# Two of twelve gate and up products placed at the end of the half slot before

## The chip, the cores and the metric

The kernel runs on one core of one Trainium2 chip. The metric is device time of one launch in microseconds, the median of several runs. One execution was also recorded by the hardware profiler; all rows below come from that one.

## The reference

One transformer layer over 8 batches of 512 tokens with 256 features, all in fp32, inputs drawn at random. Attention has 32 query heads and 8 key heads of 8 features each; the feed-forward part has 1024 hidden features and keeps the two largest of every four.

```python
q, k, v = x @ Wq.T, x @ Wk.T, x @ Wv.T          # heads of 8; rope on q and k
attn = softmax(einsum('bhqd,bhkd->bhqk', q, k) * 8 ** -0.5)
x = layernorm(x + merge(einsum('bhqk,bhkd->bhqd', attn, v)) @ Wo.T)
h = silu(x @ w_gate) * (x @ w_up)
h = keep_two_largest_of_four(h)
x = layernorm(x + h @ w_down)
```

## The kernel before

The program is written out by hand, engine by engine, with semaphores between the engines; each engine carries out its instructions in the order in which they stand. An outer loop of steps runs over the batches (-1 to 8). A step is software-pipelined: it holds the attention of one batch (stage B), the projections of the next ones (Z, A, M) and the rest of the batch before (F). A step has 32 slots of two halves each.

What every half slot of a step with a real batch holds on TensorE is a burst (`burst`): two matmuls of key scores into the one pair of banks `ps_s` (`key_scores`, L562) and two of max scores into the three banks `ps_m` (`max_scores`, L548), from which VectorE takes row maxima (L874). The key scores wait until ScalarE's exponential of the half slot before (L749, `ps_s` to `prob`) is done. In the second half the values follow, four products with `prob` into `ps_o` (`values`, L578; the profile shows eight records). In named half slots, a fixed table (`MB_USES`) puts transposes or the qkv projection on a side bank `mb`, ahead of the values.

The feed-forward part is worked off in units, half a batch (256 tokens) each. A unit has 8 pieces f of 128 hidden features, one in a slot: relative slots 6 to 13 of the unit (`GU_AT` = 6), which are slots 26 to 31 and 0, 1 for a unit of the first half, and slots 10 to 17 of the next step for the second. In the first half of such a slot, behind the burst, TensorE makes twelve products (`gate_up`, L667 to L669): for gate (columns 0 to 255 of the bank `ma`) and then for up (columns 256 to 511) two chunks of features in three products each, high and rest parts of a split into fp32r. ScalarE then takes the tanh of gate (L812), and in the second half VectorE, between that half's two row maxima, makes gate (L910) and hid (L913) from the bank. Hid's end counts up the semaphore `ma_read`, for which the next slot's `gate_up` waits, since `ma` is one bank. ScalarE's magnitude (L819) reads hid. From slot 17 of the unit on, `down` (L679) adds the second projection into the same bank.

The order on TensorE in a slot with gate and up is: first half: burst, wait for `ma_read`, twelve products, side work; second half: burst, side work, values of the slot before. VectorE's order in the second half is: row maximum, gate, hid, row maximum.

Of the kernel before, what the change touches and what calls it, by code (L numbers as in the profile page):

```python
# [38 lines left out]
KC = D // P  # L39
QK = (H + KV) * HD  # L40
QKV = QK + KV * HD
SLOTS = 32
# [12 lines left out]
HALF = S // 2  # L55
# [9 lines left out]
GU_AT = 6  # L65
# [18 lines left out]

FILL_START, FILL_QKV, FILL_WAIT, FILL_MAX, FILL_KEY = 20, 16, 56, 5, 6

QKV_SLOTS = [slot for (slot, _), name, _ in MB_USES if name.startswith("qkv")]

LAG = {"Z": 2, "A": 1, "M": 1, "B": 0, "F": -1}
# [18 lines left out]
def key_tile(slot, i):  # L108

    eight = slot // 4 % 4  # L110
    return 2 * eight + i % 2, i // 2, slot % 4, slot // 16


class Batch:
# [21 lines left out]
    @property  # L136
    def index(self):
        return self.count(1, 0)


def mb_uses(step, slot, half):

    for at, name, stage in MB_USES:
        if step.first == -1 and stage == "Z":
            at = (at[0] + 3, at[1])
        if at == (slot, half):
            yield name, stage
# [42 lines left out]
def units(step, slot):  # L190

    last, this = step.plus(-1), step
    for unit, at in ((Unit(last, 0), slot + SLOTS - WINDOW[0]), (Unit(last, 1), slot - WINDOW[1]),
                     (Unit(this, 0), slot - WINDOW[0])):
        if unit.real:
            yield unit, at
# [4 lines left out]
def ma_count(unit, name):  # L201

    at = {"wo": 0, "dn": 11}[name] if name in ("wo", "dn") else 2 + int(name[2:])
    v = unit.count(10, at)

    return v if unit.batch.r is not None else min(max(v, 1), 20 * B)


def ma_free(unit, name):

    v = ma_count(unit, name) - 1
    return v if unit.batch.r is not None else max(v, 0)


def steps():

    for it in range(-1, B + 1):
        yield Batch(it)


def layer_kernel(nc, x, xT, wqkv, wo, wg, wu, wd, ident, cos, sin, out):
    nc.disable_value_cache = True
    with ExitStack() as ctx:
        def sb(name, shape, dt=F32):
            return ctx.enter_context(nc.sbuf_tensor(name, shape, dt))

        def ps(name, shape, dt=F32):
            return ctx.enter_context(nc.psum_tensor(name, shape, dt))

        def sem(name):  # L230
            return ctx.enter_context(nc.semaphore(name))
# [6 lines left out]
        wgu_sb = sb("wgu_sb", [P, 2, 2, KC, 8, P], F32R)  # L238
# [35 lines left out]
        feat_high = sb("feat_high", [P, KC, HALF], F32R)  # L274
        feat_rest = sb("feat_rest", [P, KC, HALF], F32R)
# [22 lines left out]
        ma = ps("ma", [P, 512])  # L298
# [25 lines left out]
        ma_filled, ma_read = sem("ma_filled"), sem("ma_read")  # L324
# [205 lines left out]
        def _(pe):  # L530
            def fill(count):

                for _ in range(count):
                    nc.tensor.matmul(ma[:, 0:HALF], filler[:, 0:P], filler[:, P:P + HALF], start=True, stop=True)  # L534
# [33 lines left out]
            def values(b, quad):  # L568

                if quad == 0:  # L570
                    pe.wait_ge(v_built, b.count(1, 1))
                if quad % 8 == 0:
                    pe.wait_ge(oT_copied, b.count(4, quad // 8))
                pe.wait_ge(exp_done, b.count(HALVES, 2 * quad + 2))
                for i in range(4):
                    g, pair, kt, hf = key_tile(quad, i)
                    at = 2 * (i % 2) + pair
                    mm = nc.tensor.matmul(ps_o[32 * at:32 * at + 32, :], v_aug[b.parity][:, kt, g, :],  # L578
                                          prob[:, (4 * quad + i) % 8, :], start=(quad % 8 == 0), stop=(quad % 8 == 7))
                mm.then_inc(pv_done, 1)  # L580
# [65 lines left out]
            def project(step, unit):  # L646

                pe.wait_ge(weights_in, 16 * 4)
                pe.wait_ge(ma_read, ma_free(unit, "wo"))
                pe.wait_ge(mb_read, mb_count(step, f"oT{unit.half}"))  # L650
                for t in range(2):
                    for kc in range(KC):
                        mm = nc.tensor.matmul(ma[:, t * D:(t + 1) * D], attn_T[:, kc, t * P:(t + 1) * P],  # L653
                                              wo_sb[:, kc, :], start=(kc == 0), stop=(kc == KC - 1))
                mm.then_inc(ma_filled, 1)

            def gate_up(step, unit, f):

                pe.wait_ge(ma_read, ma_free(unit, f"gu{f}"))
                if f == 0:  # L660
                    pe.wait_ge(rest_made, unit.count(1, 1))
                    pe.wait_ge(weights_split, 2)
                for r in range(2):
                    out_ = ma[:, r * HALF:(r + 1) * HALF]
                    for kc in range(KC):
                        w_high, w_rest = wgu_sb[:, 0, r, kc, f, :], wgu_sb[:, 1, r, kc, f, :]
                        nc.tensor.matmul(out_, w_high, feat_rest[:, kc, :], start=(kc == 0), stop=False)  # L667
                        nc.tensor.matmul(out_, w_rest, feat_high[:, kc, :], start=False, stop=False)  # L668
                        mm = nc.tensor.matmul(out_, w_high, feat_high[:, kc, :], start=False, stop=(kc == KC - 1))  # L669
                mm.then_inc(ma_filled, 1)  # L670

            def down(unit, k):

# [10 lines left out]
            def burst(step, slot, half):  # L684


                bM, bB = step.plus(LAG["M"]), step.plus(LAG["B"])
                for i in (2 * half, 2 * half + 1):
                    if bB.real:
                        key_scores(step, slot, i)  # L690
                    if slot < SLOTS - LEAD and bB.real:
                        max_scores(bB, 4 * (slot + LEAD) + i)
                    if slot >= SLOTS - LEAD and bM.real:
                        max_scores(bM, 4 * (slot + LEAD - SLOTS) + i)

            for step in steps():
                bB, bF = step.plus(LAG["B"]), step.plus(LAG["F"])
                first = step.r is None and step.first == -1
                if first:
                    for tt in range(TT):  # L700
                        side_mb(step.plus(tt // 2 - 1), f"qkv{tt}", step.plus(1))
                    fill(FILL_QKV)
                for slot in range(SLOTS):
                    if first and slot == SLOTS - LEAD:
                        fill(FILL_WAIT)
                    for half in range(2):
                        burst(step, slot, half)
                        if first and slot >= SLOTS - LEAD:
                            fill(FILL_MAX)
                        if bB.first == 0 and half == 0 and not bF.real and slot not in QKV_SLOTS and slot < WINDOW[0] + GU_AT:  # L710

                            if slot > WINDOW[0]:
                                pe.wait_ge(ma_read, ma_count(Unit(bB, 0), "wo"))
                            if slot != WINDOW[0] + WO_AT:
                                fill(FILL_KEY)
                        for unit, at in units(step, slot):
                            if half == 0 and at == WO_AT:
                                project(step, unit)
                            if half == 0 and GU_AT <= at < GU_AT + 8:
                                gate_up(step, unit, at - GU_AT)  # L720
                            if half == 0 and DN_AT <= at < DN_AT + 5:
                                for k in range(DN_FROM[at - DN_AT], DN_FROM[at - DN_AT + 1]):
                                    down(unit, k)
                        for name, stage in mb_uses(step, slot, half):
                            b = step.plus(LAG[stage])
                            if b.real and not (first and stage == "A" and name.startswith("qkv")):
                                side_mb(step, name, b)
                        if half == 1 and slot == 0 and bF.real:
                            values(bF, SLOTS - 1)
                        if half == 1 and slot > 0 and bB.real:  # L730
                            values(bB, slot - 1)


        @block.scalar
# [438 lines left out]
```

## Time and profile before

| | us |
|---|---|
| median of 3 runs (lowest to highest) | 1140.83 (1137.77 to 1142.81) |
| the profiled execution | 1138.68 |
| its span, first to last instruction | 1136.9 |
| busy: TensorE matmuls, VectorE, ScalarE, GpSimd | 1049.9, 913.6, 711.9, 481.7 |

Matmuls are pipelined and their ends are modelled, so a row's duration of a product (0.28 us) is longer than the distance to the next one (0.12 us); distances between starts are the safer measure. The busy time of TensorE's weight loads (PEld) lies beside its matmuls. A time in brackets in a row of the timeline is idle time of the engine ahead of it, with what ended it; a row of several instructions (x8) gives the time from the first one's start to the last one's end. VectorE's and ScalarE's rows can overlap the next by some 0.1 us.

### The profile page before, as it was taken

To read this page: it belongs to the slowest core of one execution; us is meant where nothing else is said; L and a number is where in the kernel's file an instruction comes from. 1 tells how busy PE (TensorE), PEld (TensorE's weight loads), DVE (VectorE), ACT (ScalarE), POOL (GpSimd) and SP (SyncE) were. 2 spreads that over 40 slices of the span, in tenths; PEclk is the share of its full clock that TensorE was granted. 3 is DMA by queue.
4 is the path that set the end of the run, shared out by engine and by line. 5 is a ranking of instruction groups with operands and counts; after the bars stand their busy time and mean duration, and the time that the engine had idled before them with its cause. 6 is when DMAs were issued, how large, how long until landed. Compare 5 with 4: busy or idle time off the path is not lost.

```text
span 1136.9 us, 19744 instructions
## 1 busy us (share of the span) xinstructions
PE 1049.9 (92%) x7210; PEld 581.1 (51%) x7210; DVE 913.6 (80%) x1844; ACT 711.9 (63%) x1032; POOL 481.7 (42%) x714
## 2 busy tenths in 40 slices
PE   7998999999999999999999999999999898989864
PEld 6644445554545455554545455554545454545454
DVE  3877789797988989897988989897988889892535
ACT  2046677676777667776767667776767566676520
POOL 5422113754176523654185524654284524234110
PEclk8989999999999999999999999999999898999988
DMA  5302300150003200140003200140004100000000
GB/s 198 47 7 40 57 2 11 30 81 2 21 20 53 39 3 19 34 77 2 21 21 53 39 12 11 37 73 2 21 3 64 28 12 10 2 21 2 19 10 10
DMA packets 22368, 34.53 MB, mean 30 GB/s; under 512 B 3584, under 2 KB 12928, under 8 KB 21888
## 3 DMA queue, kind: packets, MB, share of 16 engines
q1 hardware_dynamic: 22032, 32.88, 14.5%
q8 instruction: 57, 0.93, 0.3%
q10 hardware_dynamic: 240, 0.39, 0.2%
q14 instruction: 39, 0.32, 0.1%
HBM read 12.29 MB, written 4.19 MB: 14 GB/s over the span
## 4 chain that ended last, share of the span: by engine, by line
PE 61%; ACT 17%; DVE 10%; issue 5%; POOL 4%; DMA 1%; SPq 1%; ACTq 0%; POOLq 0%; DVEq 0%
PE ps_s L562 17%; ACT prob L749 15%; PE ma L679 9%; PE ps_o L578 8%; PE ma L667 7%; PE ma L668 5%; PE ma L669 5%; DVE row_max L874 4%; PE ps_m L548 2%; PE ma L653 2%; PE mb L591 2%; PE ma L534 2%; PE mb L636 1%; POOL hid L1066 1%; PE mb L621 1%
## 5 line engine op out<-in xcount | busy, mean ns | idle before, releaser
L874 DVE TENSOR_REDUCE row_max<-ps_m 128x1 f32<-128x512 f32 x1024 | 661.3, 682 | 127.0 <-PE ps_m L548 124.5
L749 ACT ACTIVATE prob<-ps_s 128x1024 f32<-128x1024 f32 x512 | 525.0, 1025 | 293.0 <-PE ps_s L562 282.0
L562 PE MATMUL ps_s<-q_stack,k_stack 26*128 26x512 f32 x1024 | 272.4, 497 | 40.4 <-ACT prob L749 31.1
L578 PE MATMUL ps_o<-prob,v_aug 128*32 128x512 f32 x2048 | 275.9, 611 | 0.0
L562 PEld LDWEIGHTS ps_s<-q_stack,k_stack 26*128 26x128 f32 x1024 | 107.0, 182 | 324.7 <-ACT prob L749 257.3
L548 PE MATMUL ps_m<-k_stack,q_stack 24*128 24x512 f32 x1024 | 258.5, 497 | 6.9 <-DVE row_max L874 5.8
L667 PE MATMUL ma<-feat_rest,wgu_sb 128*128 128x256 f32 x512 | 158.2, 309 | 11.7 <-DVE hid L913 10.6
L668 PE MATMUL ma<-feat_high,wgu_sb 128*128 128x256 f32 x512 | 144.9, 283 | 0.0
L669 PE MATMUL ma<-feat_high,wgu_sb 128*128 128x256 f32 x512 | 144.7, 283 | 0.0
L679 PE MATMUL ma<-wd_sb,hid 128*128 128x256 f32 x512 | 130.2, 394 | 5.3 <-DVE hid L913 3.1
L667 PEld LDWEIGHTS ma<-feat_rest,wgu_sb 128*128 128x128 f32 x512 | 97.4, 190 | 44.9 <-DVE hid L913 30.5
L679 PEld LDWEIGHTS ma<-wd_sb,hid 128*128 128x128 f32 x512 | 91.2, 189 | 32.9 <-issue 15.6
L548 PEld LDWEIGHTS ps_m<-k_stack,q_stack 24*128 24x128 f32 x1024 | 97.6, 182 | 16.1 <-issue 8.7
L1066 POOL TENSOR_TENSOR hid<-wins,hid 128x256 f32<-128x256 bf16 x112 | 85.7, 796 | 36.2 <-DVE wins L935 36.2
L669 PEld LDWEIGHTS ma<-feat_high,wgu_sb 128*128 128x128 f32 x512 | 97.8, 191 | 0.0
L668 PEld LDWEIGHTS ma<-feat_high,wgu_sb 128*128 128x128 f32 x512 | 97.8, 191 | 0.0
L429 POOL TENSOR_TENSOR wins<-beats 128x256 bf16<-128x256 bf16 x28 | 18.8, 672 | 181.4 <-DVE beats L928 181.4
L910 DVE SCALAR_TENSOR_TENSOR gate<-gate,ma 128x256 f32<-128x256 f32 x128 | 52.5, 410 | 30.7 <-ACT gate L812 30.7
L812 ACT ACTIVATE gate<-ma 128x256 f32<-128x256 f32 x128 | 49.2, 385 | 41.7 <-PE ma L669 41.7
L578 PEld LDWEIGHTS ps_o<-prob,v_aug 128*32 128x32 f32 x2048 | 40.4, 108 | 55.9 <-issue 55.2
L1034 POOL CAST max_part<-row_max 128x32 fp32r<-128x32 f32 x32 | 6.7, 209 | 141.3 <-issue 103.5
L819 ACT ACTIVATE mag<-hid 128x256 f32<-128x256 f32 x128 | 52.6, 411 | 13.8 <-DVE hid L913 13.8
(105 smaller groups left out, 1115.6 us busy)
## 6 DMA issues: line engine op xcount, KB each, us to landing
q_stack<-feat_hi SPq DMA_DIRECT2D x124, 64.0 KB
xT_sb<-in_xT SPq DMA_DIRECT2D x8, 512.0 KB, 3.7
xr<-in_x SPq DMA_DIRECT2D x16, 256.0 KB, 3.0
out<-xr SPq DMA_DIRECT2D x16, 256.0 KB, 2.2
q_stack<-feat_lo SPq DMA_DIRECT2D x62, 64.0 KB
k_stack<-feat_hi SPq DMA_DIRECT2D x64, 32.0 KB
prob<-in_wg SPq DMA_DIRECT2D x1, 1024.0 KB, 5.5
prob<-in_wu SPq DMA_DIRECT2D x1, 1024.0 KB, 7.5
```

The source lines that it names most:

```text
L548: nc.tensor.matmul(ps_m[:, n % M_BANKS, :], q_stack[b.parity][rows, place, qt * P:(qt + 1) * P], k_stack[b.parity][rows, place // 4, :], s ...
L562: mm = nc.tensor.matmul(ps_s[:, n % 2, :], k_stack[b.parity][rows, g // GROUPS, kt * P:(kt + 1) * P], q_stack[b.parity][rows, place:place ...
L578: mm = nc.tensor.matmul(ps_o[32 * at:32 * at + 32, :], v_aug[b.parity][:, kt, g, :], prob[:, (4 * quad + i) % 8, :], start=(quad % 8 == 0) ...
L667: nc.tensor.matmul(out_, w_high, feat_rest[:, kc, :], start=(kc == 0), stop=False)
L668: nc.tensor.matmul(out_, w_rest, feat_high[:, kc, :], start=False, stop=False)
L669: mm = nc.tensor.matmul(out_, w_high, feat_high[:, kc, :], start=False, stop=(kc == KC - 1))
L679: mm = nc.tensor.matmul(ma[:, t * D:(t + 1) * D], hid[:, n, t * P:(t + 1) * P], wd_sb[:, n, :], start=(k == 0), stop=(k == 15))
L749: nc.scalar.activation(prob[:, at:at + 2, :], ps_s[:, :, :], ACT.Exp, scale=SCALE).then_inc(exp_done, 1)
L819: nc.scalar.activation(mag[:, f, :], hid[:, f, :], ACT.Abs).then_inc(mag_made, 1)
L874: nc.vector.tensor_reduce(row_max[:, q % 2, qt % 2, g, place % 4:place % 4 + 1], ps_m[:, n % M_BANKS, :], AX.X, ALU.max).then_inc(maxed, 1)
L910: nc.vector.scalar_tensor_tensor(out=g, in0=g, scalar=1.0, in1=ma[:, 0:HALF], op0=ALU.add, op1=ALU.mult).then_inc(gate_made, 1)
L1066: nc.gpsimd.tensor_tensor(h, wins[:, t, j, :], h, ALU.mult).then_inc(sparse_made, 1)
```

## The change

A new constant `EARLY` = 2 and a test `values_alone`: it holds for slots 0 to 30 of a step with a real batch whose second half holds no side work (no entry of `MB_USES` of a real batch). In such a slot, if it has a piece f below 7 of a unit, the first two of the next piece's twelve products are issued at the end of the second half, behind the values, and the wait for `ma_read` stands ahead of them there. The next slot's first half then begins, behind its burst, with the third product and without that wait. `gate_up` takes the range of products as `since` and `until`; its order of products is the one before. All other instructions keep their places.

```diff
@@ -84,6 +84,9 @@
 
 FILL_START, FILL_QKV, FILL_WAIT, FILL_MAX, FILL_KEY = 20, 16, 56, 5, 6
 
+
+EARLY = 2
+
 QKV_SLOTS = [slot for (slot, _), name, _ in MB_USES if name.startswith("qkv")]
 
 LAG = {"Z": 2, "A": 1, "M": 1, "B": 0, "F": -1}
@@ -136,6 +139,11 @@
     @property
     def index(self):
         return self.count(1, 0)
+
+
+def values_alone(step, slot):
+
+    return step.real and 0 <= slot < SLOTS - 1 and not any(step.plus(LAG[stage]).real for _, stage in mb_uses(step, slot, 1))
 
 
 def mb_uses(step, slot, half):
@@ -654,20 +662,21 @@
                                               wo_sb[:, kc, :], start=(kc == 0), stop=(kc == KC - 1))
                 mm.then_inc(ma_filled, 1)
 
-            def gate_up(step, unit, f):
-
-                pe.wait_ge(ma_read, ma_free(unit, f"gu{f}"))
-                if f == 0:
+            def gate_up(step, unit, f, since, until):
+
+
+                if since == 0:
+                    pe.wait_ge(ma_read, ma_free(unit, f"gu{f}"))
+                if f == 0 and since == 0:
                     pe.wait_ge(rest_made, unit.count(1, 1))
                     pe.wait_ge(weights_split, 2)
-                for r in range(2):
-                    out_ = ma[:, r * HALF:(r + 1) * HALF]
-                    for kc in range(KC):
-                        w_high, w_rest = wgu_sb[:, 0, r, kc, f, :], wgu_sb[:, 1, r, kc, f, :]
-                        nc.tensor.matmul(out_, w_high, feat_rest[:, kc, :], start=(kc == 0), stop=False)
-                        nc.tensor.matmul(out_, w_rest, feat_high[:, kc, :], start=False, stop=False)
-                        mm = nc.tensor.matmul(out_, w_high, feat_high[:, kc, :], start=False, stop=(kc == KC - 1))
-                mm.then_inc(ma_filled, 1)
+                for n in range(since, until):
+                    r, kc, i = n // 6, n % 6 // 3, n % 3
+                    w = wgu_sb[:, (0, 1, 0)[i], r, kc, f, :]
+                    x_ = (feat_rest, feat_high, feat_high)[i]
+                    mm = nc.tensor.matmul(ma[:, r * HALF:(r + 1) * HALF], w, x_[:, kc, :], start=(n % 6 == 0), stop=(n % 6 == 5))
+                if until == 12:
+                    mm.then_inc(ma_filled, 1)
 
             def down(unit, k):
 
@@ -717,7 +726,8 @@
                             if half == 0 and at == WO_AT:
                                 project(step, unit)
                             if half == 0 and GU_AT <= at < GU_AT + 8:
-                                gate_up(step, unit, at - GU_AT)
+                                f = at - GU_AT
+                                gate_up(step, unit, f, EARLY if f > 0 and values_alone(step, slot - 1) else 0, 12)
                             if half == 0 and DN_AT <= at < DN_AT + 5:
                                 for k in range(DN_FROM[at - DN_AT], DN_FROM[at - DN_AT + 1]):
                                     down(unit, k)
@@ -729,6 +739,11 @@
                             values(bF, SLOTS - 1)
                         if half == 1 and slot > 0 and bB.real:
                             values(bB, slot - 1)
+                        if half == 1 and values_alone(step, slot):
+
+                            for unit, at in units(step, slot):
+                                if GU_AT <= at < GU_AT + 7:
+                                    gate_up(step, unit, at - GU_AT + 1, 0, EARLY)
 
 
         @block.scalar
```

## Rows read from the trace of the kernel before

**Rows 1.** The page, part 1: busy us, share of the span, instructions

```profile
PE 1049.9 (92%) x7210; PEld 581.1 (51%) x7210; DVE 913.6 (80%) x1844; ACT 711.9 (63%) x1032; POOL 481.7 (42%) x714
```

**Rows 2.** The page, part 4: engines' shares of the chain that ended last

```profile
PE 61%; ACT 17%; DVE 10%; issue 5%; POOL 4%; DMA 1%; SPq 1%; ACTq 0%; POOLq 0%; DVEq 0%
```

**Rows 3.** Waits, whole span: waiting <- waited for: us in total, times, longest

```profile
PEld ps_s L562 <- ACT prob L749: 257.3, 317, 1.7
...
PE ps_m L548 <- DVE row_max L874: 5.8, 6, 1.1
```

**Rows 4.** Timeline of slot 29, batch 2: start us, us, what [idle before]

```profile
425.72 0.50 PE L562 MATMUL ps_s<-q_stack,k_stack 26*128 26x512 f32 x1
...
426.15 1.07 PE L578 MATMUL ps_o<-prob,v_aug 128*32 128x512 f32 x8
426.26 0.69 DVE L874 TENSOR_REDUCE row_max<-ps_m 128x1 f32<-128x512 f32 x1 [0.51 <-PE ps_m L548]
426.30 1.02 ACT L749 ACTIVATE prob<-ps_s 128x1024 f32<-128x1024 f32 x1
426.87 0.41 DVE L910 SCALAR_TENSOR_TENSOR gate<-gate,ma 128x256 f32<-128x256 f32 x1
427.31 0.42 DVE L913 SCALAR_TENSOR_TENSOR hid<-gate,ma 128x256 f32<-128x256 f32 x1
...
427.37 0.50 PE L562 MATMUL ps_s<-q_stack,k_stack 26*128 26x512 f32 x1 [0.16 <-ACT prob L749]
...
427.81 0.39 PE L667 MATMUL ma<-feat_rest,wgu_sb 128*128 128x256 f32 x1
...
428.01 1.03 ACT L749 ACTIVATE prob<-ps_s 128x1024 f32<-128x1024 f32 x1 [0.69 <-PE ps_s L562]
428.03 0.28 PE L668 MATMUL ma<-feat_high,wgu_sb 128*128 128x256 f32 x1
...
429.22 0.28 PE L669 MATMUL ma<-feat_high,wgu_sb 128*128 128x256 f32 x1
...
429.43 0.49 PE L562 MATMUL ps_s<-q_stack,k_stack 26*128 26x512 f32 x1
```

**Rows 5.** Timeline of slot 26, batch 2, second half, with transposes

```profile
415.09 1.07 PE L578 MATMUL ps_o<-prob,v_aug 128*32 128x512 f32 x8
...
416.09 0.49 PE L562 MATMUL ps_s<-q_stack,k_stack 26*128 26x512 f32 x1
```

**Rows 6.** Timeline at the first and the last of the 51 places

```profile
165.75 0.42 DVE L913 SCALAR_TENSOR_TENSOR hid<-gate,ma 128x256 f32<-128x256 f32 x1
...
165.80 0.50 PE L562 MATMUL ps_s<-q_stack,k_stack 26*128 26x512 f32 x1 [0.16 <-ACT prob L749]
...
1012.05 0.42 DVE L913 SCALAR_TENSOR_TENSOR hid<-gate,ma 128x256 f32<-128x256 f32 x1
1012.05 0.49 PE L562 MATMUL ps_s<-q_stack,k_stack 26*128 26x512 f32 x1 [0.15 <-ACT prob L749]
...
1012.52 0.39 PE L667 MATMUL ma<-feat_rest,wgu_sb 128*128 128x256 f32 x1
```

**Rows 7.** Timeline of slot 29 in the first half of batch 7

```profile
1060.15 1.06 PE L578 MATMUL ps_o<-prob,v_aug 128*32 128x512 f32 x8
...
1060.69 0.42 DVE L913 SCALAR_TENSOR_TENSOR hid<-gate,ma 128x256 f32<-128x256 f32 x1
...
1061.34 0.50 PE L562 MATMUL ps_s<-q_stack,k_stack 26*128 26x512 f32 x2
```

**Rows 8.** Timeline at the start of slot 20, batch 3

```profile
515.52 0.47 PE L548 MATMUL ps_m<-k_stack,q_stack 24*128 24x512 f32 x1 [1.06 <-DVE row_max L874]
```

**Rows 9.** Windows: us, busy of PE PEld DVE ACT POOL, granted clock, DMA, GB/s

```profile
425.72:429.43 3.71, 3.55 (x30) 2.02 (x30) 3.17 (x7) 2.74 (x4) 0.17 (x1) 1.00 0.30 83
...
1086.00:1100.00 14.00, 9.62 (x60) 8.14 (x58) 3.78 (x10) 4.15 (x9) 2.36 (x4) 1.00 0.00 1
1100.00:1120.00 20.00, 11.37 (x60) 10.08 (x60) 9.20 (x27) 4.02 (x10) 0.00 (x0) 0.74 0.04 14
```

## Prediction

> **What bounds the kernel now.** I read the page's shares first. TensorE is busy for 92% of the span, VectorE for 80%, ScalarE for 63% [rows 1], and the chain that ended last lies for 61% on TensorE and for 17% on ScalarE [rows 2]. So TensorE's program order is what counts, and the next question is what TensorE waits for. The list of waits has one large entry: the weight load of the key scores waits 257.3 us for the exponential, 317 times [rows 3]. Part of that lies beside running matmuls, but it shows the beat of the kernel. One pair of PSUM banks holds the key scores, so each half slot is: a burst of two key scores and two max scores, then other matmuls while ScalarE takes the exponential, then the next burst. The third view is the timeline of one slot that the change touches, slot 29 of the step of batch 2 [rows 4]. Its second half begins with a burst at 425.72, the values follow at 426.15 for 1.07 us, the exponential runs from 426.30 to 427.32, and the next burst starts at 427.37.
>
> How long is TensorE idle there? In slot 26, where transposes stand in the same half slot and the exponential is not last, the values start at 415.09 with the same 1.07 us and the burst starts at 416.09 [rows 5], 0.07 before the modelled end. So in slot 29 TensorE is free at 426.15 + 1.07 - 0.07 = 427.15 and idles 0.22 until 427.37. This is the hole that the two moved products, 2 x 0.12 us, would fill.
>
> **What the products wait for.** They write the bank "ma", which gate and up of the slot itself still occupy. It comes free when VectorE has made hid. On VectorE that is the last step of a chain that starts with the same burst: row maximum at 426.26 (it waited 0.51 for the max scores), gate at 426.87, hid from 427.31 to 427.73 [rows 4]. Hid therefore ends 0.36 after the next burst has started and 0.58 after TensorE was free. The kernel before hides this, because the next burst (0.44 us, 427.37 to 427.81) stands between the values and the first product, which starts 0.08 after hid [rows 4]. The cover is exactly that burst, and the change takes it away: the wait moves ahead of the burst.
>
> **Counting the places.** The condition of the diff (a real batch, no transpose in the second half, gate and up of a following f) holds in slots 27, 29, 30 in the first step, in slots 0, 14, 15, 16, 27, 29, 30 in the next six, and in slots 0, 11, 13 to 16, 27 to 30 in the last: 3 + 42 + 10 = 55 of 112. I compared hid with the next key score in all of them. In 51, from batch 0's first to the last unit but one, hid ends 0.34 to 0.44 after the key score starts: the first has 166.17 against 165.80, the last 1012.47 against 1012.05 [rows 6]. In the other 4 (first half of batch 7, where no maxima are left to take) hid ends 1061.11 against 1061.34, so 0.23 before it [rows 7].
>
> **The sum for one of the 51, on slot 29.** After hid's end at 427.73 the product starts 0.05 later, as in the row where nothing else held it (1012.47 to 1012.52) [rows 6]: 427.78. The second product comes 0.22 later (427.81 to 428.03), since the first one's weights cannot be loaded ahead of the wait; the burst comes 0.21 after the last product (429.22 to 429.43) [rows 4]. So the burst starts at 427.78 + 0.22 + 0.21 = 428.21 instead of 427.37, 0.84 later, and with it both key scores, ScalarE's exponential and VectorE's next two row maxima. Then 0.44 for the burst: 428.65. Ten products remain, not twelve: 0.22 + 8 x 0.119 (from 428.03 to 429.22 in ten steps) = 1.17, so the last starts at 429.82, and 0.21 later, at 430.03, the second half's burst starts, where it was 429.43. The slot grows by 0.60 us: 0.84 lost ahead of the burst and 0.24 won back behind it. 51 x 0.60 = 30.6 us. The chain repeats itself, since hid follows the second half's burst by the same 2.01 us (425.72 to 427.73), so it does not fade in the second of two neighbouring places.
>
> **The 4 others.** TensorE is free at 1060.15 + 1.06 - 0.07 = 1061.14, hid ends at 1061.11 [rows 7], so the products start at 1061.16 and the burst at 1061.59, 0.25 late; 0.24 comes back. About 0.
>
> **What is given back.** A delay of TensorE shortens waits in which VectorE was behind it. The kernel has 5.8 us of such waits of TensorE for a row maximum, 6 of them [rows 3]; the type is slot 20, where a max score waits 1.06 us because VectorE is still busy with comparisons and row maxima from the slots before [rows 8]. VectorE gains headway in slots 14 to 16 (its queue runs empty while TensorE waits for hid), but it must then wait for the next burst too, so not all of the 0.84 counts. Bounds 0 and 5.8; I take 3, the middle, as no row decides. No DMA, SP or POOL instruction moves, and no semaphore is added: the one wait for the bank moves. Sum: 30.6 + 0 - 3 = 27.6 us.
>
> **Against which time.** The profiled execution took 1138.68 us, span 1136.9, so 1.8 lie around the span; its sum is 1166.3. The median of three runs is 1140.83, 2.2 above it; that base gives 1168.4. I forecast 1167.
>
> **Bounds.** The trace has no place where a product follows the values. Low end: the two products cost only their spacing, 2 x 0.119 = 0.24 instead of 0.43. Then a place costs 0.41, 51 give 20.9, less 5.8 given back: 15, or 1154. High end: switching from the values to a full product exposes another weight-load step of 0.1 (the excess of 0.22 over 0.12), nothing is given back: 51 x 0.70 = 36, or 1175 to 1177 by the two bases. I take 0.43, as the nearest rows are the same products behind the same wait and the same burst behind a product.
>
> **Rivals.**
> Faster: the products fill the hole. If hid ended before 427.10, the products would run from 427.15 to 427.39 and the burst would be hardly later, while 0.24 is saved behind it: 55 x 0.22 = 12 us, so about 1127; with the dearer 0.43, nearly nothing. The deciding point is hid's end against the end of the values. The 4 places of the last unit speak for it and 51 against. Hid would have to come 0.6 us earlier, and its chain (row maximum, gate, hid) starts with a max score that the change leaves where it is. Chance 0.03.
> No change: the delay is taken up elsewhere. TensorE waits 257.3 us for the exponential [rows 3], and if those were slack, 30 us would vanish: about 1139. Against it: the exponential at 428.01 starts behind the key score, so it moves with it. Only the 5.8 us for row maxima are of another kind. Chance 0.04.
> Much slower: longer idle times cost TensorE its clock. In the slot shown the granted clock is 1.00 (2.4 GHz) with 3.55 of 3.71 us busy; in the tail, where TensorE was busy 9.62 of 14.00 us, the clock was still 1.00, and in the 20 us behind that it was 0.74, so partly at 1.2 GHz [rows 9]. With the change TensorE would be busy 3.55 of about 4.31 us in such a slot, between these. If the twelve products of the 55 slots ran at the lower level, each 0.119 longer, that would be 55 x 12 x 0.119 = 79 us more, 1245 at worst. I hold it unlikely, as the places come in groups of at most four with fully busy slots around them. Chance 0.02.
> The Trainium skill, "TensorE: Matmul & The Clock Gate", section "Part 1: The HAM clock gate", says that the array is throttled to half its rate by default and that sustained activity releases it; that rule speaks for this rival, and the fall to 0.74 in the tail agrees with it, while the 1.00 in the slot shows that short waits alone do not bring it about.
>
> **How the numbers follow.** The forecast's case (the wait for hid stands ahead of the burst and moves the end) has 0.91, the others 0.03, 0.04 and 0.02. Range 1154 to 1177: the bounds of the unknown costs, which leaves out the rivals' 0.09 and some of the forecast's own edges. A measurement of this kernel tells about 0.5% (5.7 us) from no change. Slower by more: 0.91 + 0.02 = 0.93; within: 0.04; faster: 0.03.
>
> **What would show it.** In the trace after, in a slot like 29: two products between the values and the burst, the first one some 0.05 after hid's end and with hid as the releaser of TensorE's wait; the wait of the key scores for the exponential nearly gone there; the burst 0.2 after the second product; the slot 4.3 us long instead of 3.71. In the last unit's first half the slot stays at 3.65. The wait in slot 20 should shrink from 1.06. In the list of waits, TensorE's waits for hid should grow by some 51 x 0.6 = 30 us of idle time, since 427.15 to 427.78 is now idle. I am wrong if the slot grows by 0.4 or less (switches cheaper than thought), if hid comes earlier relative to its own burst than 2.01 us, if waits elsewhere shrink by much more than 5.8 us, or if the granted clock falls in these slots.

## The result and the profile after

| | before | after |
|---|---|---|
| median of 4 runs, us | 1141.32 | 1174.15 |
| lowest to highest, us | 1137.77 to 1142.81 | 1173.64 to 1178.77 |
| the profiled execution, us (span) | 1138.68 (1136.9) | 1173.82 (1172.0) |

The kernel became slower: the ratio is 1.0301, with a 95% interval from 1.0266 to 1.0337. (It is worked out from all runs, and so is not quite that of the two medians. The ratios below are to runs of the kernel before taken beside each experiment: their median was 1144.05 us for four products and for the two runs with hid earlier, and 1139.42 for the others, where one slow run of 1164.77 is left out of the ratio.) The forecast was 1167, with a range of 1154 to 1177. Lines of the kernel after have moved: key scores L570, max scores L556, values L586, gate and up L677, hid L928, exponential L764, row maximum L889.

The page of the kernel after, parts 1 and 4, answers to [rows 1, 2]:

```profile
PE 1060.1 (90%) x7210; PEld 583.8 (50%) x7210; DVE 920.4 (79%) x1844; ACT 708.3 (60%) x1032; POOL 480.7 (41%) x714
...
PE 55%; DVE 21%; ACT 12%; issue 6%; POOL 5%; DMA 1%; SPq 0%; ACTq 0%; DVEq 0%; POOLq 0%
```

The instructions are the same in number. VectorE's part in the chain that ended last has doubled, from 10% to 21%: the chain now runs through the row maxima, gate and hid. The list of waits of the kernel after answers to [rows 3]:

```profile
PEld ps_s L570 <- ACT prob L764: 207.5, 267, 1.7
...
PE ma L677 <- DVE hid L928: 39.5, 59, 1.9
...
PE ps_m L556 <- DVE row_max L889: 6.6, 6, 1.2
```

and in the kernel before the wait for hid was:

```profile
PE ma L667 <- DVE hid L913: 10.6, 8, 1.9
```

The key scores wait for the exponential 50 times less often (267 for 317), and TensorE's matmuls of gate and up wait for hid 59 times and 39.5 us, where the kernel before had 8 times and 10.6 us. So 51 new waits hold 28.9 us, 0.57 each. The timeline of slot 29, batch 2, after the change answers to [rows 4]:

```profile
434.97 0.49 PE L570 MATMUL ps_s<-q_stack,k_stack 26*128 26x512 f32 x1
...
435.41 1.07 PE L586 MATMUL ps_o<-prob,v_aug 128*32 128x512 f32 x8
435.51 0.69 DVE L889 TENSOR_REDUCE row_max<-ps_m 128x1 f32<-128x512 f32 x1 [0.45 <-PE ps_m L556]
435.54 1.02 ACT L764 ACTIVATE prob<-ps_s 128x1024 f32<-128x1024 f32 x1
436.12 0.41 DVE L925 SCALAR_TENSOR_TENSOR gate<-gate,ma 128x256 f32<-128x256 f32 x1
436.56 0.42 DVE L928 SCALAR_TENSOR_TENSOR hid<-gate,ma 128x256 f32<-128x256 f32 x1
...
437.04 0.39 PE L677 MATMUL ma<-feat_rest,wgu_sb 128*128 128x256 f32 x1 [0.57 <-DVE hid L928]
437.27 0.28 PE L677 MATMUL ma<-feat_high,wgu_sb 128*128 128x256 f32 x1
...
437.48 0.50 PE L570 MATMUL ps_s<-q_stack,k_stack 26*128 26x512 f32 x1
...
439.30 0.50 PE L570 MATMUL ps_s<-q_stack,k_stack 26*128 26x512 f32 x1
```

Hid ends at 436.98, 2.01 behind the slot's burst as before. The first moved product starts 0.06 later, the second 0.23 after it, the next burst 0.21 after that. From second burst to second burst the slot takes 439.30 - 434.97 = 4.33 us, where it took 3.71.

To see every place, I subtracted the starts of the first key score of each half slot in the two traces and took, slot by slot, from second half to second half, how much longer it became, in us. (What is left, "rest and tail", holds stretches at the lower clock, which fall elsewhere in each execution, what lies behind the last burst, and in the last two rows slots 28 and 31, which are some 0.3 us longer there.)

```
kernel                      span us   51 places  4 places  14 slots 1, 17  rest and tail
change (2 moved)             1172.0     +29.8      +0.1        +3.1            +2.1
wait alone                   1159.2     +20.3      +0.4         0.0            +1.7
2 moved, no wait             1136.7      -2.9       0.0        +3.2            -0.5
6 moved                      1197.1     +49.8      +1.6        +4.6            +4.3
4 moved                      1183.4     +37.7      +0.7        +4.5            +3.6
last piece left alone        1161.3     +21.0      +0.2         0.0            +3.2
change, hid first            1161.3      +7.5      +0.2       +11.3            +5.5
before, hid first            1173.0     +19.5       0.0        +8.0            +8.6
```

Of the 35.1 us between the two profiled executions 29.8 lie in the 51 places, 0.58 each; 0.1 in the last unit's 4; and 3.1 in slots 1 and 17, in which nothing was moved into the second half.

### The profile page after: what moved, and what is told of

The parts are those of the page before. It is cut to its first block, busy times and chain, and to the rows that moved or that the text cites. A ratio compares the mean times of both kernels' runs of the same rounds, so it can differ in the third digit from the quotient of the medians.

```text
span 1172.0 us, 19744 instructions
## 1 busy us (share of the span) xinstructions
PE 1060.1 (90%) x7210; PEld 583.8 (50%) x7210; DVE 920.4 (79%) x1844; ACT 708.3 (60%) x1032; POOL 480.7 (41%) x714
## 4 chain that ended last, share of the span: by engine, by line
PE 55%; DVE 21%; ACT 12%; issue 6%; POOL 5%; DMA 1%; SPq 0%; ACTq 0%; DVEq 0%; POOLq 0%
PE ps_s L570 15%; PE ma L677 13%; DVE row_max L889 10%; ACT prob L764 9%; PE ma L688 9%; PE ps_o L586 7%; DVE hid L928 2%; PE ma L542 2%; PE ps_m L556 2%; DVE gate L925 2%; PE ma L661 2%; PE mb L599 1%; POOL hid L1081 1%; PE mb L644 1%; DVE beats L940 1%
## 5 line engine op out<-in xcount | busy, mean ns | idle before, releaser
L889 DVE TENSOR_REDUCE row_max<-ps_m 128x1 f32<-128x512 f32 x1024 | 667.4, 684 | 151.7 <-PE ps_m L556 148.4
L764 ACT ACTIVATE prob<-ps_s 128x1024 f32<-128x1024 f32 x512 | 524.8, 1025 | 337.9 <-PE ps_s L570 326.6
L570 PE MATMUL ps_s<-q_stack,k_stack 26*128 26x512 f32 x1024 | 271.2, 498 | 34.6 <-ACT prob L764 28.0
L586 PE MATMUL ps_o<-prob,v_aug 128*32 128x512 f32 x2048 | 275.7, 611 | 0.0
L556 PE MATMUL ps_m<-k_stack,q_stack 24*128 24x512 f32 x1024 | 258.7, 498 | 7.3 <-DVE row_max L889 6.6
L570 PEld LDWEIGHTS ps_s<-q_stack,k_stack 26*128 26x128 f32 x1024 | 105.2, 182 | 276.2 <-ACT prob L764 207.5
L677 PE MATMUL ma<-feat_high,wgu_sb 128*128 128x256 f32 x1024 | 203.9, 288 | 0.0
L677 PE MATMUL ma<-feat_rest,wgu_sb 128*128 128x256 f32 x512 | 158.2, 309 | 40.6 <-DVE hid L928 39.5
L677 PEld LDWEIGHTS ma<-feat_high,wgu_sb 128*128 128x128 f32 x1024 | 163.0, 191 | 13.4 <-issue 13.4
L677 PEld LDWEIGHTS ma<-feat_rest,wgu_sb 128*128 128x128 f32 x512 | 97.3, 190 | 109.8 <-DVE hid L928 96.5
L556 PEld LDWEIGHTS ps_m<-k_stack,q_stack 24*128 24x128 f32 x1024 | 97.3, 182 | 16.5 <-issue 9.4
L586 PEld LDWEIGHTS ps_o<-prob,v_aug 128*32 128x32 f32 x2048 | 40.5, 108 | 56.2 <-issue 53.8
L1065 POOL TENSOR_SCALAR var_eps<-mv 128x2 f32<-128x2 f32 x32 | 7.3, 228 | 124.1 <-DVE mv L919 123.6
L542 PE MATMUL ma<-filler 128*128 128x256 f32 x338 | 56.9, 312 | 1.3 <-DVE filler L875 1.3
```

Of the source, the lines that this page charges most:

```text
L556: nc.tensor.matmul(ps_m[:, n % M_BANKS, :], q_stack[b.parity][rows, place, qt * P:(qt + 1) * P], k_stack[b.parity][rows, place // 4, :], s ...
L570: mm = nc.tensor.matmul(ps_s[:, n % 2, :], k_stack[b.parity][rows, g // GROUPS, kt * P:(kt + 1) * P], q_stack[b.parity][rows, place:place ...
L677: mm = nc.tensor.matmul(ma[:, r * HALF:(r + 1) * HALF], w, x_[:, kc, :], start=(n % 6 == 0), stop=(n % 6 == 5))
L764: nc.scalar.activation(prob[:, at:at + 2, :], ps_s[:, :, :], ACT.Exp, scale=SCALE).then_inc(exp_done, 1)
L889: nc.vector.tensor_reduce(row_max[:, q % 2, qt % 2, g, place % 4:place % 4 + 1], ps_m[:, n % M_BANKS, :], AX.X, ALU.max).then_inc(maxed, 1)
```

## The experiments

**The wait alone.** All products back in the first half; the wait stays where the change put it.

```diff
-                                gate_up(step, unit, f, EARLY if f > 0 and values_alone(step, slot - 1) else 0, 12)
+                                gate_up(step, unit, f, 0, 12)
...
-                                    gate_up(step, unit, at - GU_AT + 1, 0, EARLY)
+                                    pe.wait_ge(ma_read, ma_free(unit, f"gu{at - GU_AT + 1}"))
```

> All twelve products stand in the first half again; only the wait for the bank stays at the end of the second half, behind the values, in the 55 places. Theory (the wait ahead of the burst is the price): on slot 29 the burst starts at hid's end + 0.05 = 427.78 instead of 427.37, 0.41 late, and nothing is won back or lost behind it: 51 x 0.41 = 21 us, so about 1162; the 4 places of the last unit 0; slots 1 and 17 as long as before. Rival (it is the two products, their weight loads and the two more switches that cost): no cost without them, 1141.

Measured: 1162.77 us, ratio 1.0205 (1.0183 to 1.0228); 0.40 us in each of the 51 places, 0 in slots 1 and 17. In its list of waits the key scores now wait for hid, 51 times:

```profile
PE ps_s L570 <- DVE hid L928: 28.9, 51, 0.6
```

These 28.9 us are more than the 20.3 by which the places grew, as TensorE had waited there before too, 0.16 us a place for the exponential [rows 4]. The wait by itself, with no product moved, makes two thirds of the loss. The rival that blames the products alone falls.

**The products without the wait.** They go to the bank of the values' sums, ahead of the values, so that gate's sum lacks them; the wait for "ma" stands in the first half again.

```diff
-            def gate_up(step, unit, f, since, until):
+            def gate_up(step, unit, f, since, until, bank=ma):
...
-                if since == 0:
+                if until == 12:
                     pe.wait_ge(ma_read, ma_free(unit, f"gu{f}"))
...
+                                    gate_up(step, unit, at - GU_AT + 1, 0, EARLY, ps_o)
                         if half == 1 and slot == 0 and bF.real:
                             values(bF, SLOTS - 1)
```

> The two products are issued in the second half without any wait: they go to the bank of the values' sums, just ahead of the values, and the wait for the gate and up bank stands in the first half ahead of the third product. (Gate so lacks two of its six products in these places, and the values' sums have them added: part of the computation is changed.) Theory: TensorE is free of values and products at 427.15 + 0.22 + 0.21 = 427.58, the burst is 0.21 late, 0.24 comes back: about -0.03 a place, and slots 1 and 17 are 0.22 longer (14 x 0.22 = 3): 1141 + 1 = 1142, between 1138 and 1146. Rival 1 (the products or their switches cost the 0.6): 1174. Rival 2 (a filled hole saves 0.22 in each of 55): 1129.

Measured: 1140.64 us, ratio 1.0012 (0.9994 to 1.0029), no difference. Slot 29 of this kernel:

```profile
427.08 0.49 PE L570 MATMUL ps_s<-q_stack,k_stack 26*128 26x512 f32 x1
...
427.52 0.39 PE L677 MATMUL ps_o<-feat_rest,wgu_sb 128*128 128x256 f32 x1
...
427.74 0.28 PE L677 MATMUL ps_o<-feat_high,wgu_sb 128*128 128x256 f32 x1
427.95 1.06 PE L586 MATMUL ps_o<-prob,v_aug 128*32 128x512 f32 x8
...
428.95 0.49 PE L570 MATMUL ps_s<-q_stack,k_stack 26*128 26x512 f32 x1
```

The two products take 427.52 to 427.95, 0.43 us with the two switches, not 2 x 0.12. The next burst starts 1.87 behind the last one, where it was 1.65 (425.72 to 427.37 in [rows 4]): 0.22 late, and about 0.24 comes back. So the hole of 0.22 us is real, but filling it was worth only 0.06 a place (2.9 us in 51), and slots 1 and 17 take 3.2 us back. Without the wait the moved products were free of charge and without profit, as 0.22 of their 0.43 us lay in the hole. Behind the wait the hole is used up before they start, so they cost 0.43 and give back 0.24: that 0.19 is the other third of the loss, 0.40 + 0.19 = 0.59 for the 0.58 measured. The rival that a filled hole pays 12 us falls too.

**Six and four products instead of two.**

```diff
-EARLY = 2
+EARLY = 6
```

> Six products instead of two stand at the end of the second half. Theory (a fixed price of wait and switch for a place, whatever the count): lost ahead of the burst 0.84 + 4 x 0.119 = 1.32, won back 6 x 0.119 = 0.71, so 0.61 a place, 31 us as with two; in slots 1 and 17 ScalarE's chain sets the length, so the 0.71 is lost there again, 14 x 0.69 = 9.7 us; with 1 to 2 us elsewhere 1182. Rival 1 (each moved product costs 0.3): three times the loss of 33, 1240. Rival 2 (the 0.22 of slots 1 and 17 has nothing to do with what was won back before it): 1174.

Measured: 1198.31 us, ratio 1.0514 (1.0496 to 1.0531): a miss of all three expectations. A place costs 0.98, and even the last unit's 4 cost 0.40. What failed is the part won back behind the burst. Slot 29 with six moved:

```profile
443.15 0.39 PE L677 MATMUL ma<-feat_rest,wgu_sb 128*128 128x256 f32 x1 [0.56 <-DVE hid L928]
...
444.05 0.49 PE L570 MATMUL ps_s<-q_stack,k_stack 26*128 26x512 f32 x1
...
444.68 1.03 ACT L764 ACTIVATE prob<-ps_s 128x1024 f32<-128x1024 f32 x1 [2.00 <-PE ps_s L570]
...
445.76 0.49 PE L570 MATMUL ps_s<-q_stack,k_stack 26*128 26x512 f32 x1 [0.29 <-ACT prob L764]
```

The first half now ends with TensorE waiting for the exponential. It cannot be shorter than from key scores over the exponential to key scores, 445.76 - 444.05 = 1.71 us (in a second half that was 1.65, 425.72 to 427.37 in [rows 4]); the first half took 2.06 before (427.37 to 429.43), so at most 0.35 can be won back, however many products leave it: 1.32 - 0.35 = 0.97. To test this floor, four products (`EARLY = 4`):

> Four products moved instead of two. Theory, mended by the run with six: ahead of the burst 0.84 + 2 x 0.119 = 1.08 is lost; behind it the first half cannot be shorter than key score to exponential's end to next key score, 1.71 (with six products 444.05 to 445.76), so only 2.06 - 1.71 = 0.35 is won back: 0.73 a place, 51 x 0.73 = 37, 4 x 0.15 in the last unit, 14 x 0.33 = 5 in slots 1 and 17: 1140 + 43 = 1183. Rival (no such floor; the price of a place is the same for any count): 0.61 a place; rival (the price grows by product): 0.8 a place halfway between two and six.

Measured: 1185.21 us, ratio 1.0377 (1.0343 to 1.0411), and 0.74 a place, 0.17 in each of the last unit's 4, as the floor says; 0.61 and 0.8 do not fit.

**The last piece left alone.**

```diff
-                                gate_up(step, unit, f, EARLY if f > 0 and values_alone(step, slot - 1) else 0, 12)
+                                gate_up(step, unit, f, EARLY if 0 < f < 7 and values_alone(step, slot - 1) else 0, 12)
...
-                                if GU_AT <= at < GU_AT + 7:
+                                if GU_AT <= at < GU_AT + 6:
```

> The change without the last of the seven places of a unit (the eighth piece's products stay in the first half): slots 0 and 16 of steps 1 to 7, 14 of the 55 places, are as before. Theory: 14 x 0.58 = 8.1 us less for the places and 14 x 0.22 = 3 us less in slots 1 and 17, which follow them: 1174 - 11 = 1163. Rival (slots 1 and 17 are longer for another reason, as the late start of the values' copy): 1174 - 8 = 1166, and these two slots stay 0.22 longer than before.

Measured: 1164.47 us, ratio 1.0223 (1.0203 to 1.0243). Slots 0 and 16 are within 0.06 of before, and slots 1 and 17 are back at 0.00, while the other 37 places still cost their 0.5 to 0.6. So the 3.1 us of slots 1 and 17 belong to the moved products of the last piece. ScalarE's timeline shows why. First slot 17 of batch 2 in the kernel before:

```profile
375.25 0.50 PE L562 MATMUL ps_s<-q_stack,k_stack 26*128 26x512 f32 x1 [0.16 <-ACT prob L749]
...
375.89 1.03 ACT L749 ACTIVATE prob<-ps_s 128x1024 f32<-128x1024 f32 x1 [0.69 <-PE ps_s L562]
...
376.81 0.58 ACT L756 COPY oT_sb<-ps_o 128x512 f32<-128x512 f32 x1
...
377.92 1.02 ACT L749 ACTIVATE prob<-ps_s 128x1024 f32<-128x1024 f32 x1
...
379.00 0.50 PE L562 MATMUL ps_s<-q_stack,k_stack 26*128 26x512 f32 x1
```

and then after the change:

```profile
384.00 0.50 PE L570 MATMUL ps_s<-q_stack,k_stack 26*128 26x512 f32 x1
...
384.63 1.02 ACT L764 ACTIVATE prob<-ps_s 128x1024 f32<-128x1024 f32 x1 [1.54 <-PE ps_s L570]
...
385.56 0.58 ACT L771 COPY oT_sb<-ps_o 128x512 f32<-128x512 f32 x1
...
386.60 1.03 ACT L764 ACTIVATE prob<-ps_s 128x1024 f32<-128x1024 f32 x1
...
387.69 0.50 PE L570 MATMUL ps_s<-q_stack,k_stack 26*128 26x512 f32 x1 [0.38 <-ACT prob L764]
```

In these slots ScalarE copies the values' sums between its two exponentials, besides magnitude and tanh. From the first half's key scores to the next slot's it took 3.75 before and 3.69 after: two products fewer, 0.24 us of TensorE, shortened it by 0.06. TensorE waits 0.38 for the second exponential instead. What had been won back in the first half was lost in the second.

**Hid earlier.** VectorE makes gate and hid ahead of the second half's row maxima; once with the change, once with the kernel before.

```diff
-                    if half == 1 and GU_AT <= rel < GU_AT + 8:
-                        swiglu(unit, rel - GU_AT)
...
+                            if i == 2:
+                                for unit, rel in units(step, slot):
+                                    if GU_AT <= rel < GU_AT + 8:
+                                        swiglu(unit, rel - GU_AT)
                             if i % 2 == 1:
                                 between(step, slot, half)
```

> The change, and VectorE makes gate and hid ahead of the second half's two row maxima instead of between them. Theory: hid then ends 1.39 us behind the burst instead of 2.01 and TensorE no longer waits for it at the moved products (free of the values at 1.43); on slot 29 the next burst starts at 1.43 + 0.43 = 1.86 and not 2.50. But the row maximum of the second half now ends at about 2.05, and the next half's first max score waits for that bank: 0.2 a place takes the place of 0.6. With 0.3 in slots 28 and 31 and 0.2 in slots 1 and 17 (14 each): 51 x 0.2 + 4.5 + 3 = 18, so 1159, between 1153 and 1164. Rival (hid's time is not the price): no better than 1174.

> The kernel before, with VectorE's order of the run above and no product moved. Theory: nothing waited for hid ahead of the burst, so nothing is won; the max score's wait for the row maximum (from 1.65 to 2.05 behind the second half's burst) costs 0.4 in each slot with gate and up that has no transposes, 51 to 65 of them, and 0.3 to 0.4 in slots 28, 31, 1 and 17: about 1141 + 21 + 9 = 1171, between 1160 and 1175, and so slower than the same order with the products moved (1159): there the products fill a hole that is really there. Rival (moved products never pay): no slower than that run.

Measured: 1163.03 us with the change, ratio to the kernel before 1.0179 (1.0145 to 1.0212), and 1169.51 without it, 1.0220 (1.0182 to 1.0259). The runs of the two overlap; in their traces a place costs 0.15 with the products moved and 0.38 without. Slot 29 of the first of the two:

```profile
432.30 0.49 PE L570 MATMUL ps_s<-q_stack,k_stack 26*128 26x512 f32 x1
...
432.82 0.42 DVE L925 SCALAR_TENSOR_TENSOR gate<-gate,ma 128x256 f32<-128x256 f32 x1 [0.75 <-ACT gate L827]
...
433.28 0.42 DVE L928 SCALAR_TENSOR_TENSOR hid<-gate,ma 128x256 f32<-128x256 f32 x1
433.62 2.55 DVE L889 TENSOR_REDUCE row_max<-ps_m 128x1 f32<-128x512 f32 x4
433.75 0.39 PE L677 MATMUL ma<-feat_rest,wgu_sb 128*128 128x256 f32 x1
...
434.19 0.49 PE L570 MATMUL ps_s<-q_stack,k_stack 26*128 26x512 f32 x1
...
434.36 0.49 PE L556 MATMUL ps_m<-k_stack,q_stack 24*128 24x512 f32 x1
```

Hid ends 1.40 behind the burst, the product starts 1.45 behind it and the next burst 1.89; the row of the product has no idle time of TensorE ahead of it. The new wait stands inside the burst: the max score follows the first key score by 0.17, as the row maxima come later, behind a VectorE that waited 0.75 for ScalarE's tanh. The signs came out as expected, and both totals lie within their bounds; in slots 1 and 17 I expected 0.2 with the products and 0.3 to 0.4 without, and the traces have 0.8 and 0.6, whose cause stays open. Hid's time is thus the price of the change: moved ahead, most of the 0.58 goes. But the place in VectorE's queue is no free gift either, and no run with this order beats the kernel before. Within this order, though, the moved products do pay in the places: 0.38 - 0.15 = 0.23 us each, 12 us in 51, of which slots 1 and 17 take 3.3 back.

## Why the prediction was right, and where it missed

*The places and the price of one.* Right. 51 places with 0.60 each were forecast; the trace has 51 new waits for hid and 0.58 a place (29.8 us for 30.6). Its parts came out as rows of after: 0.06 for 0.05 from hid to the product, 0.23 for 0.22 to the second, 0.21 to the burst, hid 2.01 behind its own burst.

*The 4 places of the last unit.* Right: 0.1 us in all.

*What is given back.* Wrong, and this is the step that failed: "I take 3, the middle". Nothing came back. TensorE's waits for row maxima did not shrink, they are 6.6 us where they were 5.8; the wait in slot 20 [rows 8] is still there, 1.08 us in batch 2 of the kernel after, here with a row of slot 18:

```profile
390.83 0.36 DVE L897 RECIPROCAL recip<-mb 128x32 f32<-128x32 f32 x1 [0.19 <-PE mb L599]
...
397.26 0.47 PE L556 MATMUL ps_m<-k_stack,q_stack 24*128 24x512 f32 x1 [1.08 <-DVE row_max L889]
```

VectorE's headway ends in slot 18, where it stands idle for TensorE's transposes; what makes it late in slot 20 (two comparisons, the keep and the row maxima) starts behind that point. From this reciprocal to the max score it is 6.43 us after the change (390.83 to 397.26) and the same 6.43 before (382.14 to 388.57). The prediction took the wait alone, and not the point ahead of it at which VectorE meets TensorE again.

*What was left out.* "0.24 won back behind it" was taken to hold in every place. In slots 1 and 17 ScalarE's chain undoes it, 3.1 us; the run without the last piece shows that. With the 3 us above, this is 6 of the 7 us between forecast and result. The rest of the difference in the profiled executions, 2.1 us, lies behind the last burst (2.4 us there), where the program was not changed. Windows of about 19 us from that burst on, of the kernel before:

```profile
1067.02:1086.00 18.98, 13.42 (x73) 9.46 (x73) 14.57 (x45) 4.47 (x9) 1.18 (x4) 0.91 0.00 0
```

and of the kernel after, with the window of its slot 29 ahead of it:

```profile
434.97:439.30 4.33, 3.76 (x31) 2.08 (x30) 3.41 (x7) 2.59 (x4) 0.23 (x1) 1.00 0.33 100
1099.73:1118.73 19.00, 13.42 (x66) 9.03 (x66) 14.64 (x45) 4.57 (x10) 1.11 (x3) 0.78 0.00 0
```

The same instructions had a mean granted clock of 0.91 there and of 0.78 here, and 66 instead of 73 matmuls fell into the window. Most of the 2.4 us lies in one row of 24 products of `down`: 5.45 us in the kernel before (from 1083.00, granted clock 1.00) and 7.74 after (from 1115.97, granted clock 0.70, so in part at 1.2 GHz). Why the stretch at the lower level lies elsewhere stays open; the tails of the experiments differ from that of before by -3.0 to +3.7 us. That the result still lies within the range is in part luck: the upper bound allowed for a dearer switch, which did not come, and that left the room which slots 1 and 17 and the tail took.

*The rivals.* Faster: refuted; the run without the wait shows that even with no wait at all the filled hole brings 0.06 a place, nearer to the "nearly nothing" of the dearer price than to 12 us. No change: refuted; the exponential moved with the key scores. Much slower by the clock: in slot 29 the granted clock is 1.00 after the change too, with 3.76 us busy in 4.33, and over the whole execution its mean is 0.980 in both kernels. The rule of the Trainium skill ("TensorE: Matmul & The Clock Gate", "Part 1: The HAM clock gate") that the array runs at half its rate until sustained activity releases it took no part in these slots.

## What to carry to other kernels

Idle time of an engine is a place for moved work only if the work's own inputs and its bank are free by then: compare the end of the last reader of the bank with the start of the hole, place by place, and look at what stands behind the wait in program order. Two short products between work of another shape cost 0.43 us and not 0.24, so filling a hole of 0.22 was worth only 0.06 a place, even without a wait. And work that is taken out of a half is won back only down to the next floor, here the exponential's 1.71 us, or ScalarE's copy.

## What the runs showed that was not expected

The price of a place rose with the number of products moved (0.58, 0.74, 0.98 for two, four and six), since with two the first half was at 1.82 us, already near its floor of 1.71. Slots 1 and 17, in which nothing was added, lost what the slot before them had won. And VectorE's headway in the places shortened none of its later waits. The price of the wait alone was expected (0.41 a place) and measured (0.40), but it is worth remembering: 1.8% of the kernel for an instruction that does no work.
